# Sorting 25,000 edges in a graph network: records reloaded contiguously, one-hot rows of the high digits made by ScalarE, steps reordered

## The diff under test

Records come in with the tiles of one partition side by side, and the scatter into relation order writes row `p * 196 + t` instead of `t * 128 + p`, so that both loads of the records are contiguous for each partition. In the position pass, ScalarE makes the one-hot rows of the high digits as Relu(1 - |digit - high|), the records are scattered straight from the loaded tile, the four rank operations of a key come ahead of its four reductions over the looked-up rows, and the low digits of the next step's first key are made and transposed within the present step. The programs of ScalarE and GpSimd for the pass are written out in full instead of looped.

```diff
--- before.py
+++ after.py
@@ -174,3 +174,4 @@
         rel, rel_pos = ph.sb("rel", [P, NT]), ph.sb("rel_pos", [P, NT])
-        rel_at = ph.sb("rel_at", [P, NT], I32)
+        rel_at, rel_i, rel_row, rel_tile = (ph.sb(n, [P, NT], I32) for n in ("rel_at", "rel_i", "rel_row", "rel_tile"))
+        rel_rowf, rel_tilef, rel_atf = (ph.sb(n, [P, NT]) for n in ("rel_rowf", "rel_tilef", "rel_atf"))
         of_rel, up_to, moved = ([ph.sb(f"{n}{v}", [P, NT]) for v in range(R + 1)] for n in ("of_rel", "up_to", "moved"))
@@ -193,3 +194,5 @@
         rank, looked, posf = two("rank", [P, U]), two("looked", [P, U]), two("posf", [P, U])
-        pos, recst = two("pos", [P, U], I32), two("recst", [P, U, 4], I32)
+        pos = two("pos", [P, NT], I32)
+        less_hi = two("less_hi", [P, NT])
+        apart = two("apart", [P, U, HIW], F16)
         place = two("place", [P, HI])
@@ -209,3 +212,3 @@
             "hot", "counted", "table", "before", "ends", "first_place", "hot2", "loT_ps", "loT", "rank", "look",
-            "looked", "own_counts", "place", "posf", "pos", "scattered", "keys_of")}
+            "looked", "own_counts", "place", "posf", "pos", "scattered", "keys_of", "apart", "hib2")}
         block = ph.block()
@@ -214,3 +217,3 @@
         def _(sp):
-            sp.dma_start(rec[:], records.rearrange("(t p) f -> p t f", p=P)).then_inc(s["loaded"], 16)
+            sp.dma_start(rec[:], records).then_inc(s["loaded"], 16)
             sp.dma_start(iota[:], const["iota"][:, 0:HIW]).then_inc(s["loaded"], 16)
@@ -233,3 +236,3 @@
             sp.wait_ge(s["by_rel"], 16 * NT)
-            sp.dma_start(recs[:], by_rel.rearrange("(t p) f -> p t f", p=P)).then_inc(s["recs"], 16)
+            sp.dma_start(recs[:], by_rel.rearrange("(p t) f -> p t f", p=P)).then_inc(s["recs"], 16)
             sp.wait_ge(s["keys_turned"], 1)
@@ -310,9 +313,21 @@
             dve.wait_ge(s["rel_step"], 9 + R)
-            dve.tensor_copy(rel_at[:], moved[R][:]).then_inc(s["rel_at"], 1)
+            dve.tensor_copy(rel_i[:], moved[R][:]).then_inc(s["rel_step"], 1)
+            dve.wait_ge(s["rel_step"], 10 + R)
+            dve.tensor_scalar(rel_tile[:], rel_i[:], 7, None, ALU.arith_shift_right)
+            dve.tensor_scalar(rel_row[:], rel_i[:], P - 1, None, ALU.bitwise_and).then_inc(s["rel_step"], 1)
+            dve.wait_ge(s["rel_step"], 11 + R)
+            dve.tensor_copy(rel_tilef[:], rel_tile[:])
+            dve.tensor_copy(rel_rowf[:], rel_row[:]).then_inc(s["rel_step"], 1)
+            dve.wait_ge(s["rel_step"], 12 + R)
+            dve.scalar_tensor_tensor(out=rel_atf[:], in0=rel_rowf[:], scalar=float(NT), in1=rel_tilef[:], op0=ALU.mult,
+                                     op1=ALU.add).then_inc(s["rel_step"], 1)
+            dve.wait_ge(s["rel_step"], 13 + R)
+            dve.tensor_copy(rel_at[:], rel_atf[:]).then_inc(s["rel_at"], 1)
 
-            def one_hot(g, k, made):
+            def one_hot(g, k, made, high=True):
                 for j in range(U):
                     at = bass.ds(g * U + j, 1)
-                    dve.tensor_scalar(lob[k][:, j, :], digits[:, 0:P], lo[k][:, at], None, ALU.is_equal)
-                    ins = dve.tensor_scalar(hib[k][:, j, :], digits[:], hi[k][:, at], None, ALU.is_equal)
+                    ins = dve.tensor_scalar(lob[k][:, j, :], digits[:, 0:P], lo[k][:, at], None, ALU.is_equal)
+                    if high:
+                        ins = dve.tensor_scalar(hib[k][:, j, :], digits[:], hi[k][:, at], None, ALU.is_equal)
                 ins.then_inc(made, 1)
@@ -367,3 +382,5 @@
             digits_of(recs, 1)
-            dve.sem_inc(s["keys"], 1)
+            for k in both:
+                ins = dve.tensor_scalar(less_hi[k][:], hi[k][:], -1.0, None, ALU.mult)
+            ins.then_inc(s["keys"], 1)
             dve.wait_ge(s["keys_T"], 1)
@@ -373,7 +390,9 @@
 
-            def position(g, first):
-                for k in both:
-                    if not first:
-                        dve.wait_ge(s[f"own_counts{k}"], g)
-                    one_hot(g, k, s[f"hot2{k}"])
+            def low_digits(g, k, first):
+                if not first:
+                    dve.wait_ge(s[f"own_counts{k}"], g)
+                one_hot(g, k, s[f"hot2{k}"], high=False)
+
+            def position(g, first, more):
+                low_digits(g, 1, first)
                 for k in both:
@@ -382,8 +401,8 @@
                         dve.wait_ge(s[f"posf{k}"], g)
+                    if k:
+                        dve.wait_ge(s["rank0"], g + 1)
+                    elif not first:
+                        dve.wait_ge(s["rank1"], g)
                     for j in range(U):
                         n = P * (j + 1)
-                        if k:
-                            dve.wait_ge(s["rank0"], g + 1)
-                        elif not first:
-                            dve.wait_ge(s["rank1"], g)
                         ins = dve.scalar_tensor_tensor(out=same[j][:, 0:n], in0=keys_of[k][:, 0:n],
@@ -391,9 +410,12 @@
                                                        op0=ALU.is_equal, op1=ALU.mult, accum_out=rank[k][:, j:j + 1])
-                        if j == U - 1:
-                            ins.then_inc(s[f"rank{k}"], 1)
+                    ins.then_inc(s[f"rank{k}"], 1)
+                    if k and more:
+                        low_digits(g + 1, 0, False)
+                    dve.wait_ge(s[f"hib2{k}"], g + 1)
+                    if k:
+                        dve.wait_ge(s["looked0"], (g + 1) * U)
+                    elif not first:
+                        dve.wait_ge(s["looked1"], g * U)
+                    for j in range(U):
                         dve.wait_ge(s[f"look{k}"], g * U + j + 1)
-                        if k:
-                            dve.wait_ge(s["looked0"], (g + 1) * U)
-                        elif not first:
-                            dve.wait_ge(s["looked1"], g * U)
                         dve.tensor_tensor_reduce(hit[j][:], ps_look[k][j % 2][:, 0:HI], hib[k][:, j, 0:HI], 1.0, 0.0,
@@ -403,9 +425,12 @@
                     if not first:
-                        dve.wait_ge(s[f"scattered{k}"], 16 * U * g)
+                        dve.wait_ge(s[f"pos{k}"], g)
                     dve.scalar_tensor_tensor(out=posf[k][:], in0=looked[k][:], scalar=1.0, in1=rank[k][:],
                                              op0=ALU.add, op1=ALU.add).then_inc(s[f"posf{k}"], 1)
-                    dve.tensor_copy(recst[k][:], recs[:, bass.ds(g * U, U), :])
                     dve.wait_ge(s[f"posf{k}"], g + 1)
-                    dve.tensor_copy(pos[k][:], posf[k][:]).then_inc(s[f"pos{k}"], 1)
-            steps(dve, NC, position)
+                    dve.tensor_copy(pos[k][:, bass.ds(g * U, U)], posf[k][:]).then_inc(s[f"pos{k}"], 1)
+            low_digits(0, 0, True)
+            position(0, True, True)
+            with dve.Fori(1, NC - 1) as g:
+                position(g, False, True)
+            position(NC - 1, False, False)
 
@@ -451,11 +476,14 @@
 
-            def position(g, first):
-                def turn_and_count(k):
-                    pe.wait_ge(s[f"hot2{k}"], g + 1)
-                    if not first:
-                        pe.wait_ge(s[f"loT{k}"], g)
-                    for j in range(U):
-                        ins = pe.transpose(ps_loT[k][:, j * P:(j + 1) * P], lob[k][:, j, :], ident_b[:])
-                    ins.then_inc(s[f"loT_ps{k}"], 1)
+            def turn(g, k, first):
+                pe.wait_ge(s[f"hot2{k}"], g + 1)
+                if not first:
+                    pe.wait_ge(s[f"loT{k}"], g)
+                for j in range(U):
+                    ins = pe.transpose(ps_loT[k][:, j * P:(j + 1) * P], lob[k][:, j, :], ident_b[:])
+                ins.then_inc(s[f"loT_ps{k}"], 1)
 
+            def position(g, first, more):
+                def count_own(k):
+
+                    pe.wait_ge(s[f"hib2{k}"], g + 1)
                     if not first:
@@ -466,2 +494,4 @@
                     pe.wait_ge(s[f"loT{k}"], g + 1)
+                    if not first:
+                        pe.wait_ge(s[f"place{k}"], g)
                     for j in tiles:
@@ -472,8 +502,16 @@
 
-                turn_and_count(0)
                 look(0, (0, 1))
-                turn_and_count(1)
+                turn(g, 1, first)
                 look(0, (2, 3))
-                look(1, range(U))
-            steps(pe, NC, position)
+                count_own(0)
+                look(1, (0, 1))
+                if more:
+                    turn(g + 1, 0, False)
+                look(1, (2, 3))
+                count_own(1)
+            turn(0, 0, True)
+            position(0, True, True)
+            with pe.Fori(1, NC - 1) as g:
+                position(g, False, True)
+            position(NC - 1, False, False)
 
@@ -481,13 +519,38 @@
         def _(act):
-            def position(g, first):
-                for k in both:
-                    act.wait_ge(s[f"loT_ps{k}"], g + 1)
```

(55 more changed lines are left out.)

## What the kernel has to compute

```python
    edge_index = jnp.stack([src, dst])
    x = _layernorm(x + _L0_gnn_ref(x, edge_index, edge_type_4, ...), axis=-1)   # attention by relation
    x = _layernorm(x + _L1_gnn_ref(x, edge_index, L1_gnn_W2, L1_gnn_W3), axis=-1)
    x = _layernorm(x + _L2_gnn_ref(x, ..., src, dst, edge_type_2), axis=-1)     # edge perceptrons
    x = _layernorm(x + _L3_gnn_ref(x, ...), axis=-1)                            # hypergraph convolution
    return x
    ...
    # in each of them, for example:
    out = jax.ops.segment_sum(attn[:, None] * x2[src], dst, num_segments=x.shape[0])
```

## The kernel as it stood

| what | value |
|---|---|
| time, median of 3 runs | 7048.43 us (7041.51 to 7072.16) |
| profiled execution | 7048.9 us, span 7047.1 us |
| mean granted TensorE clock of the span | 0.748 |
| window 323 to 1045 us (position pass from its first steps on): DVE busy | 596.18 us |
| same window: PE, ACT, POOL busy | 470.72, 103.21, 384.08 us |
| same window: granted clock | 0.84 |
| whole span: DVE, POOL, PE, ACT busy | 4485.1, 4687.2, 4199.1, 1662.7 us |

### Profiler output for the unedited kernel

How to read it: one execution, slowest core, us unless ns; L and a number is a source line. 1 busy time by engine, 2 the same in 40 slices (tenths; PEclk the granted TensorE clock), 3 DMA queues, 4 the chain that set the end, 5 groups by cost and what they waited for, 6 DMA issues and landing times. The chain is left out here.

```text
span 7047.1 us, 84844 instructions
## 1 busy us (share of the span) xinstructions
PE 4199.1 (60%) x21321; PEld 2577.5 (37%) x21321; DVE 4485.1 (64%) x10675; ACT 1662.7 (24%) x2854; POOL 4687.2 (67%) x4218
## 2 busy tenths in 40 slices
PE   5266655888567777755568868878886543441111
PEld 1133323555333333333334434445554432430010
DVE  8488875888578888878844434457886345433333
ACT  0011113555255555520012212211111101210000
POOL 6555543777688888857767754435555776677777
PEclk8688887999677777755679989988888655555555
DMA  1111114677534434334444444444444679662332
GB/s 7 14 37 37 37 41 167 252 258 260 166 119 121 122 118 122 108 96 133 129 122 130 130 112 142 142 127 135 143 142 120 200 199 227 192 163 80 83 81 71
DMA packets 600630, 895.58 MB, mean 127 GB/s; under 512 B 236609, under 2 KB 254774, under 8 KB 600409
## 3 DMA queue, kind: packets, MB, share of 16 engines
q1 hardware_dynamic: 453017, 678.61, 31.1%
q0 software_dynamic: 119168, 163.02, 11.1%
q10 hardware_dynamic: 28224, 51.39, 1.9%
HBM read 611.32 MB, written 287.86 MB: 128 GB/s over the span
## 5 line engine op out<-in xcount | busy, mean ns | idle before, releaser
L152 POOL DMA_INDIRECT l_seen_found<-node_rows,l_seen_index x392 | 417.4, 1065 | 119.5 <-issue 106.7
L1929 DVE SCALAR_TENSOR_TENSOR l_msg<-l_ps_m,l_eb,l_kind 64x512 f32<-64x512 f32 x147 | 109.0, 742 | 529.6 <-PE l_ps_m L1822 523.4
L2038 PE MATMUL l3d_ps_src<-l3d_ident,l3d_src_tile 128*128 128x128 f32 x196 | 53.3, 427 | 648.4 <-DMA l3d_src_tile<-edge_tab,rows_at_sum_s 628.1
L152 POOL DMA_INDIRECT l_src_tile<-t_h,rows_at_last_r x196 | 221.6, 1131 | 295.4 <-PE l_ps_src L1495 216.2
L157 POOL DMA_INDIRECT out<-l_put_tile,l_put_index x196 | 214.8, 1096 | 281.4 <-DMA l_put_index<-f_put_d 209.9
L505 POOL DMA_INDIRECT by_dst<-sort_recst,sort_pos x196 | 194.0, 990 | 309.2 <-DVE sort_pos L409 272.7
L470 PE MATMUL sort_ps_look<-sort_place,sort_loT 128*128 128x391 f32 x784 | 354.3, 584 | 60.4 <-DVE sort_looked L399 60.4
L1495 PE MATMUL l_ps_src<-l_ident,l_src_tile 128*128 128x128 f32 x784 | 159.2, 337 | 360.1 <-DMA l_src_tile<-t_x,rows_at_last_r 138.2
L1833 PEld LDWEIGHTS l_ps_out<-l_n,l_hid 65*128 65x128 f32 x1176 | 311.9, 326 | 76.6 <-issue 56.3
L1833 PE MATMUL l_ps_out<-l_n,l_hid 65*128 65x128 f32 x1176 | 306.1, 385 | 2.3 <-ACT l_hid L1864 2.3
L152 POOL DMA_INDIRECT l_src_tile<-in_x,l_src_at x196 | 250.2, 1277 | 82.7 <-issue 50.8
(11 more groups left out here) (495 smaller groups left out, 14081.1 us busy)
## 6 DMA issues: line engine op xcount, KB each, us to landing
t_x<-dense_x SPq DMA_DIRECT2D x147, 512.0 KB, 5.8
t_h<-dense_h SPq DMA_DIRECT2D x98, 512.0 KB, 3.9
l_only<-onehot SPq DMA_DIRECT2D x196, 256.0 KB, 4.6
sort_keys_of<-keys_flat SPq DMA_DIRECT2D x98, 256.0 KB, 3.1
dense_x<-in_x SPq DMA_DIRECT2D x49, 512.0 KB, 5.6
out<-dense_x SPq DMA_DIRECT2D x49, 512.0 KB, 2.6
l_reset<-f_reset_d SPq DMA_DIRECT2D x98, 256.0 KB, 3.4
l_dst_tile<-t_x SPq DMA_DIRECT2D x98, 256.0 KB
```

The lines of the kernel that those rows point to most:

```text
L152: pool.indirect_dma_start(out=tile[:, u, :], out_offset=None, in_=table, in_offset=bass.IndirectOffsetOnAxis(ap=index[:, u:u + 1], axis=0) ...
```

## Timing with the edit

New time over old: 0.9906, so faster.

The changed kernel takes 6992.59 us (median of 4 runs, 6974.2 to 6993.73) against 7051.94 us for the kernel before, measured beside it: ratio 0.9906, 95% interval 0.9878 to 0.9934 (the ratio is reckoned over all runs; the quotient of the two medians is 0.9916). It is faster, by 59 us, where 187 us had been forecast.

What follows compares the result with a forecast made beforehand. The prediction took VectorE, with TensorE in turns, to set the sort's position pass, above a GpSimd floor. Savings of 164 (pass), 13 (reload) and 12 us (first load), less 2 for index arithmetic, gave 187 us: 6861 us, range 6810 to 6935.

Steps and rivals of the forecast that it cites:

- the right stages and the right sign: Sort only: the start, a reload and the position pass of 49 steps get shorter; chance 0.96 that the kernel is faster.
- the 164 forecast: Position pass in the sort: from about 714 us to about 550 us, 164 us less.
- Grouping lets matmuls run under the ranks: Position pass: four rank operations ahead of four look-up reductions let matmuls run under them; 11.2 us a step, from 14.6.
- some 2 us: Position pass: pipeline waits and loop overhead per step, added to 8.9 us of VectorE work to give 11.2 us.
- VectorE's remaining work of 8.9 us a step: Position pass: 596 us busy, less 135 us for high digits' rows and 23 us for the records' copy, leaves 438 us.
- Its starting point: Position pass before the change: 49 steps, about 714 us or 14.6 us a step.
- The scatters stay at GpSimd's pace: Sort, ahead of the reload: the 196 scatters into the reordered table keep their pace, so no time is gained or lost.
- The two loads, 12 and 13 us: Start and reload in the sort: first load of records about 12 us shorter, reload of the reordered records 13 us shorter.
- The 3 us for the reload: Reload of the reordered records: 3 us with 3136 bytes per partition, where 16-byte pieces took 16.5 us.
- The added index arithmetic: Ahead of the scatters into relation order: costs some 2 us more.
- ScalarE off the chain at 9.9 us a step: Position pass: eight Abs and two Relu take 7.7 us, 9.9 with four copies; below 11.2 and mostly off the chain.
- The GpSimd floor of 500 us: Position pass: eight scatters at 970 ns and 305 ns of issue set a floor of 10.2 us a step, 500 us in all.

## Afterwards

### Why the prediction was wrong

It named the right stages and the right sign, but forecast 6861 us, 187 less, where 59 less came. The main cause: **the new order leaves VectorE with nothing to do while the third and fourth look-up of each key are made.** With all four ranks done first, the four reductions stand together, and only two PSUM banks (pieces of TensorE's output memory) serve the look-ups of a key, so a step waits in series for reduction, matmul, reduction. With ranks and reductions alternating again, the next step's low digits ahead of both, and all else as changed, VectorE's wait for look-ups went from 122.8 us to nothing, the position pass from 667 to 527 us and the whole to 0.9698 of the time before, in place of 0.9906. Without the grouping, then, the change took the pass from 723 to 527 us, 196 less and more than the 164 forecast; the grouping cost 140 of them.

- **"Grouping lets matmuls run under the ranks", 11.2 us a step: wrong, and the failed step.** A step took 13.6 us. Grouping hid the first two look-ups of each key and laid bare the other two: in one step 0.53 us of wait in the first key, where the granted clock was 1.00, and 1.34 and 0.73 us in the second, where it was 0.50. The forecast allowed "some 2 us" a step for waits and loop overhead (2.3 in its sum); VectorE stands idle 3.3 us a step grouped, and 0.8 us alternating. The alternating order has 10.8 us a step, so the forecast pace was within reach, but not in this order.
- **VectorE's remaining work of 8.9 us a step: too small.** It is 504 us over 49 steps, 10.3 us, 66 us more than the forecast's 438. The sum took the high digits' rows off at the 135 us that their group counts as busy, but a group's busy time counts parts that overlap with the neighbours. With the rows back on VectorE alone, its busy time grew by 98 us and the pass by 84: that is what the offload is worth. Of the 66 us this is 37. Another 7 are the start of the pass, which the forecast's window left out (596 us busy in place of 603), and 17 come with the grouping, as the same instructions are busy for 487 us in the alternating order. Where the last 5 come from is not known.
- **The two terms together** are the 2.4 us missed per step, 1.4 of work and 1.0 of waits: 667 us for the pass and not 550. Its starting point was low as well, 714 us where the whole pass took 723.5, so that of the saving 108 us are missing.
- **"The scatters stay at GpSimd's pace": 23 us off in the profiled execution.** They took 282.3 us in place of 259.4, because a scatter lasts 1.27 us in place of 0.96 while VectorE's one-hot operations run beside it in one of two rhythms. With the count pass held back until all have landed, all take 0.96 us; with the layout alone changed, to the same rows, the phase took 258.5 us. This is not shown to be the change's doing: three variants with the changed kernel's program up to the position pass took 258.9, 259.1 and 282.0 us. In the short rhythm the gain would be some 82 us (an estimate, 59 and 23), still far from 187. The Trainium skill, "SBUF — State Buffer", section "Who interferes with whom", says that VectorE's `tensor_scalar`, in its modes with two ports, can contend with GpSimd for one shared pair of ports, and that issue order decides who blocks. The trace agrees that the two hold each other up: scatters lose 0.31 us in one rhythm, and VectorE's operation 0.1 us in the other. Which port it is, no run here shows.
- **The two loads, 12 and 13 us: right.** 13.2 and 13.4 us came. The 3 us for the reload had no row behind it; 3.08 was measured. The added index arithmetic cost 1.6 us, forecast 2.
- **ScalarE off the chain at 9.9 us a step: right in the sum.** Its four groups are 9.6 us a step. The terms were off in opposite directions: an Abs takes 613 ns and not 484, a Relu 1602 ns and not four times 484. The Trainium skill, "ScalarE: Activation LUTs", section "What ACT_TABLE_LOAD costs", gives about 280 ns plus 0.833 ns per element with a per-partition bias, an estimate of 607 and 1586 ns; the trace agrees.
- **The GpSimd floor of 500 us** was not reached by this change. With the alternating order the pass, at 527 us, comes close to it: GpSimd waited only 30 us for places in 506 us of it, and still had scatters to make for 17.8 us behind it.

What stays open: how the waits split between the two banks, the lower clock, and the transposes of the next step's low digits, behind which the second key's third look-up stands in TensorE's program. If the second key too waited only 0.53 us, the waits would be 1.5 us a step shorter, some 75 us of the pass; this is an estimate from one step. Sixteen filler transposes in one of TensorE's gaps moved the slow stretch to the other key and gave 12 us of the pass. And what decides which rhythm the scatters fall into was not found; both occur within one execution of the kernel before.

### What to carry to other kernels

With two buffers between two engines, keep other work of the consumer between its reads. Grouping like operations hides the first two results and exposes the rest; ask which operations are left when the third result is due. Before taking work off an engine, price it by the distance between starts (here 0.23 us for 392 columns, 90 us for 392 of them, where the pass gained 84), not by the group's busy time (135 us). Where a GpSimd scatter chain is critical, VectorE's dense short operations beside it belong in the sum as a range (here 259 to 282 us).

### What the runs showed that was not expected

- **Two rhythms.** Scatters of 0.97 us every 1.28 us, with one of VectorE's operations 0.1 us longer per scatter (0.41 in place of 0.31), and scatters of 1.27 us every 1.575 us with VectorE undisturbed. In the second, a scatter starts with every fourth pair of one-hot operations (171.82 and 173.40 us), and this holds for over 100 us. The count pass took 166 us mostly in the first (31.7 to 198.0, kernel before) and 155 us in the second (20.2 to 174.9, changed kernel). The critical chain was GpSimd's, so the rhythm that suits VectorE costs the kernel 23 us. Kernels with one and the same program up to that point showed either.
- **The clock followed the order of VectorE's instructions.** TensorE did the same matmuls in both orders. The granted clock was 0.87 grouped, where TensorE was busy 465 of 674 us, and 1.00 alternating, where it was busy 394 of 506 us. It is not the length of the gap before a stretch that tells them apart: in the grouped order the clock was 1.00 behind one gap of 2.03 us and 0.50 behind one of 1.95.
